# Two recurrent layers: the end of one chunk in one fixed order with the front of the next

## The diff under test

The loops over chunks go; each engine's program is now written out for all four chunks, and in it the end of chunk c is interleaved with the front of chunk c + 1, in one fixed order. One table, `TOGETHER`, gives PE's order (0 is the chunk that ends, 1 the next); the programs of DVE, ACT and POOL follow it by hand. The next chunk's first norm, up to the mixing input `xx`, moves into the scan, one piece at a step; PE transposes it after the scan's product 12 (layer b) or 9 (layer d). The second norm gets tiles of its own, so that it can run while the next chunk's `xn` and `sx` are in use. ACT waits for the scan's last readers before it overwrites the decay, the value and the receptance.

```diff
+TOGETHER = (("lora", 1, 2), ("var", 0, 2), ("mix", 1, 4), ("dec1", 1, 1), ("mix", 1, 2), ("dec2", 1, 2), ("key", 1, 2),
+            ("mix", 1, 2), ("att", 0, 2), ("val", 1, 2), ("mix", 1, 2), ("rec", 1, 2), ("xt2", 0, 2), ("gate", 1, 2),
+            ("fk", 0, 2), ("fr", 0, 2), ("fv", 0, 2))
...
+def product_order(xt_at):
...
+    for c in range(-1, CHUNKS_R):
+        n = c + 1
+        now, ahead = c >= 0, n < CHUNKS_R
+        if now:
+            for i in range(KC * HS):
+                out.append(("vb", i, c))
...
+                if ahead and i == xt_at:
+                    out += [("xt", k, n) for k in range(KC)]
...
+        for name, which, count in TOGETHER:
+            if (now, ahead)[which]:
...
-        xhat = sb("xhat", [P, CP, E])
-        xn = sb("xn", [P, KC, N])
-        sx = sb("sx", [P, KC, N])
+        stats = [sb(f"stats{i}", [P, CP, 6]) for i in range(2)]
...
+        xhat, xhat2 = [sb(n, [P, CP, E]) for n in ("xhat", "xhat2")]
+        xn, xn2 = [sb(n, [P, KC, N]) for n in ("xn", "xn2")]
+        sx, sx2 = [sb(n, [P, KC, N]) for n in ("sx", "sx2")]
...
-                chunk(0)
-                with laps(nc, pe, 1, B // CB) as c:
-                    chunk(c)
+                products()
...
+                for c in range(-1, CHUNKS_R):
+                    n = c + 1
+                    now, more = c >= 0, n < CHUNKS_R
+                    if more:
+                        ahead(n)
+                    if now:
                         for k in range(KC):
...
+                            act.activation(sq[:, k], dev[:, k], ACT.Square).then_inc(s["sq"], 1)
+                    if more:
+                        for i in range(2):
+                            read("lora", n, i, th[:, i], ACT.Tanh).then_inc(used["lora"], 1)
+                    if now:
+                        for k in range(KC):
+                            read("var", c, k, gsd[:, k], ACT.Sqrt, bias=eps[:, 0:1]).then_inc(used["var"], 1)
+                    if more:
+                        decay(n)
...
+                        copies(n, "val", vt)
+                    if now:
+                        deviation(c, 2, 0)
...
+                def ahead(c, step):
+
+                    steps = {1: "stat0", 3: "norm0", 4: "gain0", 5: "bias0", 7: "stat1", 9: "norm1", 14: "shift",
+                             15: "lora"} if after_layer0 else {3: "stat1", 5: "norm1", 12: "shift", 13: "lora"}
...
                         if i == HS + SUM_LAG:
-                            head_output(0)
-                    head_output(1)
+                            head_output(c, 0)
+                        if c + 1 < CHUNKS_R:
+                            ahead(c + 1, i)
+                    head_output(c, 1)
...
-                with laps(nc, dve, 0, B // CB) as c:
-                    chunk(c)
+                for c in range(-1, CHUNKS_R):
...
+                    if now:
+                        scan(c)
+                        deviations(c)
...
+                    if more:
+                        part_of(n, 0)
+                    if now:
+                        group_inverse(c, 0)
+                    if more:
+                        part_of(n, 1)
+                    if now:
+                        group_norm(c, 0)
+                        group_inverse(c, 1)
...
+                for c in range(-1, CHUNKS_R):
+                    if c >= 0:
+                        read_outs(c)
+                    if c + 1 < CHUNKS_R:
+                        mixes(c + 1)
+                    if c >= 0:
+                        squares(c)
```

More of the change, by code:

```diff
@@ L715 @@
             "vb": 16, "bonus": 2, "y": 2, "mean": 2, "var": 2, "att": 2, "xt2": 2, "fk": 2, "fr": 2, "fv": 2}
[L718 to L731, removed]
+TOGETHER = (("lora", 1, 2), ("var", 0, 2), ("mix", 1, 4), ("dec1", 1, 1), ("mix", 1, 2), ("dec2", 1, 2), ("key", 1, 2),
+            ("mix", 1, 2), ("att", 0, 2), ("val", 1, 2), ("mix", 1, 2), ("rec", 1, 2), ("xt2", 0, 2), ("gate", 1, 2),
+            ("fk", 0, 2), ("fr", 0, 2), ("fv", 0, 2))
+CHUNKS_R = B // CB
+def product_order(xt_at):
+    out = []
+    for c in range(-1, CHUNKS_R):
[4 more added lines that the diff above has]
+                out.append(("vb", i, c))
+                if i == HS + 1:
+                    out.append(("bonus", 0, c))
+                if ahead and i == xt_at:
+                    out += [("xt", k, n) for k in range(KC)]
+            out.append(("bonus", 1, c))
+            out += [("mean", k, c) for k in range(KC)]
+        elif ahead:
+            out += [("xt", k, n) for k in range(KC)]
+        for name, which, count in TOGETHER:
+            if (now, ahead)[which]:
+                done = sum(1 for u in out if u[0] == name and u[2] == c + which)
+                out += [(name, done + i, c + which) for i in range(count)]
     return out
@@ L809, in rwkv @@
         s = {n: sem(n) for n in names}
[L810 to L821, removed]
+        XT_AT = 12 if after_layer0 else 9
+        order = product_order(XT_AT)
+        bank, before = {}, {}
+        for n, unit in enumerate(order):
+            bank[unit] = n % 6
+            before[unit] = order[n - 6] if n >= 6 else None
         Y_BANKS = (6, 7)
@@ L844, in _, with room @@
                 cell = {}
[L846 to L854, removed]
+                def room(unit):
+                    if before[unit]:
+                        name, i, c = before[unit]
+                        pe.wait_ge(used[name], PRODUCTS[name] * c + i + 1)
                 def out(unit, rows=P, n=N):
@@ L1171, in chunk @@
                     dve.wait_ge(s["x2"], 2 * (c + 1))
[L1173 to L1174 removed]
+                for c in range(-1, CHUNKS_R):
+                    n = c + 1
+                    now, more = c >= 0, n < CHUNKS_R
+                    if now:
+                        scan(c)
+                        deviations(c)
+                    else:
+                        for step in range(KC * HS):
+                            ahead(n, step)
+                    if more:
+                        part_of(n, 0)
+                    if now:
+                        group_inverse(c, 0)
+                    if more:
+                        part_of(n, 1)
+                    if now:
+                        group_norm(c, 0)
+                        group_inverse(c, 1)
+                    if more:
+                        part_of(n, 2)
+                    if now:
+                        group_norm(c, 1)
+                    if more:
+                        part_of(n, 3)
+                    if now:
+                        add_attention(c)
+                        spread(c, 2)
+                    if more:
+                        part_of(n, 4)
+                    if now:
+                        normalize(c, 2, xhat2, "xhat2")
+                    if more:
+                        bonus_rows(n)
+                    if now:
+                        toward_ffn(c)
+                    if more:
+                        gates(n)
+                    if now:
+                        add_ffn(c)
             @block.gpsimd
```

278 lines of the change are left out of this document (151 added, 127 removed).

## The program it belongs to

```
xa = _ln(x, ln1_w, ln1_b)
sx = previous row of xa - xa
xxx = tanh((xa + sx * maa_x) @ maa_w1), five slices, each @ maa_w2
xk, xw, xv, xr, xg = xa + sx * (maa_stack + xxx)
w = exp(-exp(time_decay + tanh(xw @ td_w1) @ td_w2))
r, k, v = xr @ Wr.T, xk @ Wk.T, xv @ Wv.T
g = silu(xg @ Wg.T)
step:  a = k_t v_t;  out = r_t (u * a + s);  s = a + w_t * s
x1 = x + normalized_per_head(out) * g @ Wo.T
xc = _ln(x1, ln2_w, ln2_b);  sx2 = previous row of xc - xc
rr = sigmoid((xc + sx2 * ffn_maa_r) @ Wfr.T)
kk = square(relu((xc + sx2 * ffn_maa_k) @ Wfk.T))
return x1 + rr * (kk @ Wfv.T)
```

## Where the time went without the edit

| | |
|---|---|
| median of three runs | 3510.84 us (3501.47 to 3511.61) |
| the profiled execution, its own time | 3511.76 us |
| its span, first to last instruction | 3510.0 us |
| busy: PE, DVE, ACT, POOL | 83%, 57%, 40%, 18% of the span |
| granted TensorE clock, mean | 0.915 of full speed |
| layer b, first statistics to last residual | 1657.7 to 2191.8 us |
| layer d, the same | 2982.0 to 3492.3 us |

### Its profile

How to read it: one execution, slowest core, us unless ns; L and a number is a source line. 1 busy time by engine, 2 the same in 40 slices (tenths; PEclk the granted TensorE clock), 3 DMA queues, 4 the chain that set the end, 5 groups by cost and what they waited for, 6 DMA issues and landing times. The chain is left out here.

```text
span 3510.0 us, 64431 instructions
## 1 busy us (share of the span) xinstructions
PE 2906.9 (83%) x18753; PEld 1519.5 (43%) x18753; DVE 2009.1 (57%) x4196; ACT 1397.8 (40%) x3007; POOL 633.6 (18%) x482
## 2 busy tenths in 40 slices
PE   5899999999999999996766756699999978766775
PEld 3344444444444444442333333366666545333342
DVE  3667676767677676773646646244444420546644
ACT  2255555555555555654121121344444432121121
POOL 5222211222211222210312312000000000312321
PEclk8799999999999999998978878799999989978887
DMA  6333333333333333331000000111111000100000
GB/s 197 99 101 113 84 99 113 113 101 113 96 88 113 113 107 107 107 71 47 13 0 0 0 0 0 58 32 31 30 27 31 26 27 9 47 0 0 0 0 21
DMA packets 117129, 204.92 MB, mean 58 GB/s; under 512 B 39681, under 2 KB 84462, under 8 KB 116462
## 3 DMA queue, kind: packets, MB, share of 16 engines
q1 hardware_dynamic: 116846, 201.08, 20.0%
HBM read 156.09 MB, written 44.59 MB: 57 GB/s over the span
## 5 line engine op out<-in xcount | busy, mean ns | idle before, releaser
L589 DVE CUSTOM_DVE_ANT_0 masked<-ps_a,mask 112x750 f32<-112x750 f32 x1024 | 941.9, 937 | 377.4 <-PE ps_a L476 368.6
L549 ACT ACTIVATE probs<-ps_a 128x448 f32<-128x448 f32 (+1 forms) x1536 | 743.3, 542 | 547.2 <-PE ps_a L442 543.2
L476 PE MATMUL ps_a<-ks,q_row 96*112 96x375 bf16 x2048 | 529.4, 341 | 57.9 <-DVE part_max L589 35.6
L442 PE MATMUL ps_a<-q_sc,ks 99*128 99x448 bf16 (+1 forms) x1536 | 449.9, 359 | 50.4 <-ACT probs L549 28.6
L462 PE MATMUL ps_a<-probs,vp 128*32 128x224 f32 x6144 | 379.3, 365 | 1.2 <-ACT probs L549 0.9
L476 PEld LDWEIGHTS ps_a<-ks,q_row 96*112 96x112 bf16 x2048 | 219.7, 132 | 329.7 <-issue 269.7
L1868 DVE CUSTOM_DVE_ANT_0 f_masked<-ps_c,f_mp 112x432 f32<-112x432 f32 x256 | 145.6, 606 | 225.2 <-PE ps_c L1720 222.8
L442 PEld LDWEIGHTS ps_a<-q_sc,ks 99*128 99x128 bf16 (+1 forms) x1536 | 132.3, 100 | 282.5 <-issue 233.7
L239 POOL CAST k_piece<-kv_t 64x1500 bf16<-64x1500 f32 x32 | 45.6, 1426 | 1042.1 <-ACT kv_t L231 1041.8
L462 PEld LDWEIGHTS ps_a<-probs,vp 128*32 128x32 f32 x6144 | 164.2, 110 | 160.4 <-ACT probs L549 59.4
L218 PE MATMUL ps_a<-ctx_t,wkv 128*128 128x375 f32 x512 | 198.6, 514 | 20.1 <-DVE x_nat L350 10.8
(11 more groups left out here) (283 smaller groups left out, 3909.3 us busy)
## 6 DMA issues: line engine op xcount, KB each, us to landing
ctx_t<-in_ctx_t SPq DMA_DIRECT2D x32, 1500.0 KB, 8.9
ks<-k_scr SPq DMA_DIRECT2D x64, 562.5 KB, 5.1
mask<-in_mask SPq DMA_DIRECT2D x64, 328.1 KB, 5.3
k_scr<-k_piece SPq DMA_DIRECT2D x64, 281.2 KB, 6.5
k_scr<-k_piece SPq DMA_DIRECT2D x64, 187.5 KB, 6.8
f_context<-in_ctx_t SPq DMA_DIRECT2D x32, 375.0 KB, 3.1
k_scr<-k_piece SPq DMA_DIRECT2D x64, 93.8 KB, 7.0
q_row<-q_scr SPq DMA_DIRECT2D x64, 84.0 KB, 4.5
```

The lines of the kernel that those rows point to most:

```text
L442: mm = pe.matmul(out, ks[par][:, j, at], q_sc[par][:, j], start=True, stop=not with_mask)
L476: mm = pe.matmul(ps[0:2 * L, bank + i, 0:SC], q_row[which][:, j, h, gp * 2 * L:(gp + 1) * 2 * L], ks[which][0:SROWS, j, at], start=True, s ...
L549: act.activation(probs[t % 2][0:n, i], ps[0:n, k % SCORE_BANKS, 0:PW] .rearrange("p (h n) -> p h n", h=2), ACT.Exp).then_inc(probs_done, 1)
L589: dve.tensor_tensor_reduce(out=masked[:, u % 2], in0=two_banks(bank, 2 * L), in1=in_two(mask[which][:, c * SU:(c + 1) * SU]), scale=1.0, s ...
```

## Timing with the edit

Faster: a run takes 4.9% less time than it did.

The changed kernel takes **3335.35 us** (median of four runs, 3332.9 to 3337.22) against 3509.7 us of the kernel before in the same comparison: a ratio of 0.9507, 95% interval 0.949 to 0.9524, 174 us less. The forecast was 3335 us. The profiled execution takes 3333.71 us, 178.05 us less than the one of before that the sum was made against.

What follows compares the result with a forecast made beforehand. Outside the scan, chains on half-idle engines bound the kernel. Scan plus stretch gives periods of 103.0 us (b) and 98.1 (d), 30.4 and 28.5 less; three boundaries per layer save 177: 3511.8 - 177 = 3335 us, range 3294 to 3396.

Steps and rivals of the forecast that it cites:

- No effect: Rival for the whole kernel: nothing overlaps that didn't before; 3511 us; chance 0.02.
- lined-up chains: Rival between two scans: the fixed order lines the two chains up one behind the other; 3493 us; chance 0.10.
- low clock: Rival on PE: its clock stays low and PE becomes the bound; 71 us slower, 3583 us; chance 0.03.
- stretch: From the end of the last state to the next kv, in the engines' new order: 58.8 us.
- step 2: DVE in a row, from the first reciprocal through both group norms: 15.1 us, with 1.5 each of waiting for POOL.
- scan of b: Layer b, first kv to end of last state, with the moved norm: 44.2 us, ends 41.6 and 46.8.
- scaling steps: Norm's scaling in the scan, beside POOL's work: the next state doesn't wait, so 0.65 us comes back at each.
- scan of d: Layer d, first kv to end of last state, with the moved norm: 39.3 us, ends 38.0 and 40.6.
- rival price, 3341 us: In the scans, by the skill's rule, scaling gives nothing back: 6 us more in all, 3341 us; chance 0.3.
- Step 1: From the last state to the first reciprocal, with one more table load, two tanh and a pair of parts: 13.5 us.
- Steps 3 to 5: PE's output projection to gate 16.8 us; shift, `fk`, `fr`, `fv` 11.0; then residual to next kv 2.4.
- step 3: PE in a row from output projection to gate: 16.8 us, transposes 2.0, second norm ready within a microsecond of receptance.

Runs made afterwards that it cites:

- table of four: Kernels with end then front: norm outside the scan 3510 us, in the scan 3457; interleaved: norm outside 3344, in the scan (the changed kernel) 3335.
- serial kernel: The changed kernel with each chunk's end again wholly before the next chunk's front on PE, ACT, DVE and POOL, norm kept in the scan: 3457.06 us.

## Review

### Why the prediction was right

**The gain and its place.** It was put on two chains of half-idle engines lying beside each other, and the table of four shows that: interleaving alone gives 3510 - 3344 = 166 of the 175 us. "No effect" and the lined-up chains fell with it, and so did the low clock: it is 1.00 through the stretch from step 2 on. The price of the lined-up chains, 3493 us, was too high as well: in the kernel with one behind the other they take 3457.

**The scan of b was mis-sized.** 48.5 us lies outside the ends of 41.6 to 46.8. The step that failed is the sentence that PE's transposes "cost nothing as long as they are done four or five steps later, when the shift wants them". The transposes were done in time; what I had not followed was the banks. They move the value product 13 onto a bank that is read only at step 12. In d the transposes stand three steps earlier and the scan is 40.0 us. Moving them took 2.6 us off the scan of b.

**The scaling steps give nothing back on balance.** I took 0.65 us back at each, and the state behind the scaling is indeed 1.08 us. But the small product ahead of it, which reads two tiles, takes 1.12 us instead of 0.16; my 3.77 us of statistics and scaling held it at the price of a stage in which POOL rests. So 0.96 us goes for the 0.65, a term that I had put at nothing. Without what I took back at the scaling the scan of d comes out at 39.3 + 0.65 = 39.95 us, measured 40.0; that of b at 44.2 + 1.3 = 45.5, measured 46.0 with most of the bank wait gone. In b that is an agreement of sums: the shift's second piece, 128x16, also takes 1.12 us there (in d 0.18), and the states behind gain and bias give 0.24 and 0.36 us back. So the rival price, 3341 us, had the scans' size right, but in the changed kernel the wait is at another instruction than its rule names: the scaling's 1.38 us there are the same as in the first front. The Trainium skill's rule in "SBUF — State Buffer", "Who interferes with whom", that a tensor_scalar may wait for POOL, agrees with the scaling's 2.22 us in the kernel without the small product and with the group norm's 2.15 against 0.51 us.

**Step 1** was 0.8 us too long; the granted clock in it is 0.77, in the stage that its durations came from 0.68. The table loads came as counted, 44 in the two layers instead of 32. **Step 2**: I took 1.5 us of waiting for POOL per group norm, and the runs show 1.64. I had put it on pieces that read two tiles; it fell on the tensor_scalar, which reads one tile and two columns, because POOL's add ran when it started. **Steps 3 to 5** came out within 0.4 us each, step 3 by two errors that cancel: the transposes take 1.09 us instead of 2.0, and PE waits 1.36 us ahead of them for the second norm, which I had ready within a microsecond.

```profile
1902.27 1.09 PE L887 MATMUL ps_b<-b_ident,b_xhat 128*128 128x128 f32 x8 [1.36 <-DVE b_xhat L1091]
```

**The last end** of layer b is 2109.54 - 2059.13 = 50.4 us and that of d 50.8; before, both were 49.4.

**The hit is partly luck.** The boundaries give 172.7 us instead of 177: b 2.8 us a period too little, d 1.4 too much. In b the scan is 4.3 us longer than forecast and the stretch 1.5 shorter, in d 0.7 longer and 2.1 shorter, so errors of both signs add up to little. The 5.9 us between the two layers, which no run ties to the change, bring the profiled execution back to the forecast.

### What to carry to other kernels

Before counting a step as hidden, follow the buffers in turn that it moves, not only its own due time: two extra products shifted another onto a bank that was read late, at 10 us. Gains of two edits that fill the same idle time don't add: here the moved norm was worth 53 us alone and 8 us beside the interleaving. Once every stretch has a full engine, most of the work moved from one to the next is paid there; what the later runs took off came from waits between two engines and from PE's room in scans that also carry a norm, by changes of order of a few rows.

### What was unexpected of the hardware

The wait between DVE and POOL goes both ways, and the one that starts second takes it. DVE's gain starts first, then POOL's product; the next state comes third:

```profile
1825.12 1.20 DVE L1097 TENSOR_TENSOR b_xhat<-b_xhat,b_ln_g 128x1024 f32<-128x1024 f32 x1
...
1826.77 1.49 DVE L1184 TENSOR_TENSOR_SCAN b_state<-b_w,b_kv 128x448 f32<-128x448 f32 x1
```

```profile
1821.11 1.13 POOL L1328 TENSOR_TENSOR b_rs<-b_rt,b_state 128x448 f32<-128x448 f32 x1 [1.03 <-DVE b_state L1184]
1825.28 2.03 POOL L1328 TENSOR_TENSOR b_rs<-b_rt,b_state 128x448 f32<-128x448 f32 x1 [3.05 <-DVE b_state L1184]
```

The gain keeps its 1.20 us, POOL's product behind it takes 2.03 instead of 1.13, and the state that starts before POOL has ended takes 1.49 instead of 1.08 us. The norm's product of 128x4, which takes 0.16 us where POOL rests (in the serial kernel's second norm), costs 1.12 in the scan: what counts is the other engine's remaining time, not the size. The reciprocal is 2.94 us beside POOL's add and 2.95 without one. The same section of the Trainium skill describes this as a lock that is held for a whole instruction by whichever starts first; the rows agree.
